# Linear attention with three of four token tiles summed over a head's places by VectorE

## The edit

The number of tiles that are summed by row rises from two to three. All that hangs on it follows: the size of `qrow` and `num`, which halves go through `reduce` or `sum_row`, the operands' order in `prefix`, the tiles that `turn_q` and `rest` handle, and the counts of the waits.

```diff
--- before.py
+++ after.py
-BY_ROW = 2
+BY_ROW = 3
```

## What the kernel has to compute

```python
q = (elu(q) + 1.0) * scale
k = elu(k) + 1.0
# per head, causal over the tokens:
num = einsum('bhlm,bhme->bhle', attn, vi) + einsum('bhld,bhde->bhle', qi, S)
den = attn.sum(-1) + einsum('bhld,bhd->bhl', qi, Z)
out = num / maximum(den, 1e-06)
return out @ W_out.T
```

## The kernel as it stood

| | before |
|---|---|
| median of three runs | 911.03 us |
| profiled execution, its time / its span | 912.19 us / 910.2 us |
| PE busy in the span | 699.8 us (77%) |
| PEld (weight loads) busy | 594.5 us (65%) |
| DVE (VectorE) busy | 712.0 us (78%) |
| ACT (ScalarE) busy | 498.5 us (55%) |
| POOL (GpSimd) busy | 540.1 us (59%) |
| 580 to 600 us: PE / DVE busy | 20.00 us / 16.84 us |
| 890 to 910 us: PE / DVE busy | 3.45 us / 3.98 us |
| `sum_row` L1117, DVE, x64 | 43.7 us busy |
| `reduce` L741, PE matmul, x512 | 63.1 us busy |

### Profiler output for the unedited kernel

The page is one execution under the profiler, slowest core; times in us unless marked ns, Lnnn a source line. Parts: engine busy times, 40 slices in busy tenths (PEclk is TensorE's granted clock), DMA queues, the critical chain, the costliest instruction groups (busy, mean ns, idle before and its releaser), DMA issues.

```text
span 910.2 us, 18789 instructions
## 1 busy us (share of the span) xinstructions
PE 699.8 (77%) x4422; PEld 594.5 (65%) x4422; DVE 712.0 (78%) x1938; ACT 498.5 (55%) x1387; POOL 540.1 (59%) x532
## 2 busy tenths in 40 slices
PE   0435553007999999399999997999999999999982
PEld 0324342006888888288888886788888888788871
DVE  5789998005888888378877775889999999999992
ACT  2758776005787787367778875244343334444322
POOL 0277777777777776727300005713777777777773
PEclk9999999999999999789999998999999999999995
DMA  8723355414666666457645554112222322322221
GB/s 249 283 77 110 105 177 188 144 49 155 199 216 205 208 205 196 153 165 212 181 154 157 156 162 143 50 27 61 76 70 72 84 72 72 86 73 72 58 72 51
DMA packets 97967, 119.31 MB, mean 131 GB/s; under 512 B 16736, under 2 KB 82656, under 8 KB 97760
## 3 DMA queue, kind: packets, MB, share of 16 engines
q1 hardware_dynamic: 80736, 82.78, 29.1%
q0 software_dynamic: 17152, 35.69, 13.3%
HBM read 58.37 MB, written 60.03 MB: 130 GB/s over the span
## 4 chain that ended last, share of the span: by engine, by line
POOL 51%; PE 23%; issue 18%; ACT 2%; DVE 2%; DMA 2%; POOLq 1%; SPq 0%; DVEq 0%; ACTq 0%
POOL expert_rows L389 27%; POOL xr L408 12%; POOL W L408 11%; PE kvb L655 5%; PE ob L665 5%; PE bank L658 5%; PE bank L648 2%; PE bank L716 1%; PE bank L719 1%; PE ob L741 1%; PE kvb L689 1%; POOL expert_rows L242 1%; DMA xres<-x 1%; DMA xin<-expert_rows 1%; PE bank L705 1%
## 5 line engine op out<-in xcount | busy, mean ns | idle before, releaser
L389 POOL DMA_INDIRECT expert_rows<-xr,sidx x256 | 253.7, 991 | 119.9 <-issue 81.7
L408 POOL DMA_INDIRECT W<-expert_out,gidx x128 | 138.4, 1081 | 149.6 <-ACT wslot L484 110.9
L408 POOL DMA_INDIRECT xr<-expert_out,gidx x128 | 139.3, 1088 | 88.2 <-issue 38.1
L1034 DVE TENSOR_SCALAR glu<-kvb,wslot 128x256 f32<-128x256 f32 x192 | 92.9, 484 | 126.1 <-PE kvb L655 125.6
L490 ACT ACTIVATE xT<-bank 128x256 f32<-128x256 f32 x192 | 75.8, 395 | 131.2 <-PE bank L648 125.7
L655 PE MATMUL kvb<-xT,wslot 128*128 128x256 f32 x384 | 119.9, 395 | 17.4 <-issue 17.4
L648 PE MATMUL bank<-cst,xin 128*128 128x128 f32 x384 | 75.3, 279 | 71.9 <-DMA xin<-expert_rows 71.7
L665 PEld LDWEIGHTS ob<-wslot,hid 128*128 128x128 f32 x768 | 112.6, 192 | 14.2 <-DVE hid L1045 0.4
L665 PE MATMUL ob<-wslot,hid 128*128 128x128 f32 x768 | 117.2, 276 | 0.0
L658 PE MATMUL bank<-xT,wslot 128*128 128x256 f32 x384 | 115.4, 383 | 0.0
L484 ACT ACTIVATE wslot<-W 128x386 f32 x192 | 102.6, 535 | 1.4 <-issue 1.4
(11 more groups left out here) (155 smaller groups left out, 1422.9 us busy)
## 6 DMA issues: line engine op xcount, KB each, us to landing
xin<-expert_rows SPq DMA_DIRECT2D x192, 128.0 KB
expert_out<-yo SPq DMA_DIRECT2D x192, 128.0 KB
expert_rows<-zeros SPq DMA_DIRECT2D x50, 128.0 KB, 2.0
W<-weights SPq DMA_DIRECT2D x1, 6176.0 KB, 18.8
spill<-xc SPq DMA_DIRECT2D x16, 320.0 KB
expert_rows<-xr,sidx POOLq DMA_INDIRECT x256, 2.2
xc<-spill SPq DMA_DIRECT2D x16, 256.0 KB, 2.8
out<-xr SPq DMA_DIRECT2D x16, 256.0 KB, 2.4
```

Of the source, the lines that this page charges most:

```text
L389: pool.indirect_dma_start(out=xs[g][:, :], out_offset=bass.IndirectOffsetOnAxis(ap=sidx[:, n:n + 1], axis=0), in_=xr[:, s * L + t * E:s * ...
L408: pool.indirect_dma_start(out=yg[s % GATHERED][:, c * E:(c + 1) * E], out_offset=None, in_=yd[s // GSEQ][:, :], in_offset=bass.IndirectOff ...
L1034: TS(glu[u][:], GLB[u][:, 0:FT], wslot[q][:, WROW - 2:WROW - 1], LIMIT, ALU.add, ALU.min).then_inc(glu_ready, 1)
```

## Expected

The prediction took VectorE, in place of TensorE, to bound the attention at 20.7 us per sequence: 12 x 0.67 - 2 = +6 us, giving 917 us, range 912.5 to 922 us.

## On the chip

Slower: a run takes 1.6% more time than it did.

The changed kernel takes 932.44 us, the median of four runs (923.32 to 938.58), the kernel before 910.74 us beside it (910.34 to 911.66). The ratio is 1.016, with a 95% interval of 1.0118 to 1.0202; it is formed from the two shorter runs alone, the two longer ones being set aside as disturbed. By the medians of all runs it is 1.024. Here the spread is part of the effect: the two shorter runs too had a lower clock (0.965 and 0.963) than any run of the kernel before. Four more runs gave 921.52, 927.34, 936.40 and 939.15 us, and as the time rose the mean granted clock fell, 0.969, 0.96, 0.955, 0.946. The kernel before stayed at 906.63 to 915.49 us with clocks of 0.974 to 0.979 in the 18 runs beside these.

A forecast was written before the change was run, and what follows sets the result against it.

The forecast's parts named there:

- VectorE's pace: Attention, sequences 2 to 13: VectorE's work rises from 19.1 to 20.5 us, plus 0.2 us wait: 20.7 us, 0.67 us more each.
- TensorE's relief: Attention, third tile: TensorE loses two halves of `reduce`, gains one transpose of queries; 1.6 us less, near 18.4 us per sequence.
- The first two sequences: Sequences 0 and 1 lack the four `finish` sums, so VectorE has room; they may gain 1 us each from shorter TensorE.
- The end of the kernel: After sequence 13 frees the places for the last gathers: sixteen gathers, the weighing and the last sums stay as they were.
- The way to 925 us: Attention: VectorE keeps all its present waits, each sequence costs 1.4 us more; held less likely than the middle.
- The way to 909 us: Attention: every VectorE wait goes, adds overlap into 20.1 us, first two sequences gain 1.5 us each; chance of faster 0.06.

## Looking back

### Why the prediction was wrong

It was a forecast of 917 us, with 912.5 to 922 us as range: slower by 6 us, since VectorE would become the limit. The kernel did become slower, but by 22 us, to 932.44 us, and most of that by a mechanism that the forecast did not have.

**VectorE's pace: right.** The prediction said that VectorE goes from 19.1 to 20.5 us of work per sequence, keeps 0.2 us of waits and so sets a pace of 20.7 us in place of 20.03. At full clock the trace shows 20.68 us, of which VectorE works 20.3, and one wait of 0.34 us. With wide products put into TensorE's wait, which held the clock at 0.99 over the attention, the kernel took 914.03 us beside 912.55 us of the kernel before (ratio 1.0021); VectorE's two further sums put alone into the kernel before made it 913.80 us for 909.94. So with the clock nearly held the cost is 1.5 to 4 us, near the forecast of 6, but that nearness is in part luck: in these two kernels the stretch from the first `pk` to the last grew by 13 us, with two pauses of VectorE and a few falls in it, and the end of the kernel gave back 8 to 10 us, which the forecast had not counted.

**TensorE's relief: taken to be harmless, and that was the step that failed.** The prediction has TensorE fall from 20.0 to near 18.4 us of work per sequence and stops there: "the limit passes from TensorE to VectorE". (Its own terms, twice 0.96 less 0.2, make 1.7 us and not 1.6; measured at full clock, TensorE is busy 19.0 us. Neither matters to a pace that VectorE sets.) It priced the products of TensorE that VectorE waits for at the full clock, as the kernel before had it (1.00 from 600 to 880 us). In the changed kernel the end of a sequence has, behind the last `prefix`, only `rest` (products of 16 and 144 columns), two halves of `reduce` (16 columns for each load of weights) and waits; `rest` lay further ahead before, and the halves of `reduce` that had lain between the products of `prefix` are gone. So this stretch grew from 2.2 to 4.1 us (from the first narrow products behind `prefix` to `CB`, the keys' products from which VectorE makes `pk`). TensorE's timeline in the changed kernel, at full clock:

```profile
659.45 0.29 PE L730 MATMUL ob<-cst,pk 128*128 128x16 f32 x2
...
663.55 1.14 PE L699 MATMUL bank<-cst,xr 128*128 128x128 f32 x8
```

Behind such a stretch the granted clock falls to 0.50 for close to 7 us in many sequences. `CB`, the sums over earlier tiles and the next `prefix` then take up to twice as long, VectorE waits 3.0 us more, and the sequence takes about 24 us in place of 20.68. Nine such sequences in the profiled execution hold 27.9 us more than at full clock, of which a pause of VectorE at the loop's turn is 2 us. That is the main cause of the measured outcome.

What shows it: with six products of 128 columns put into the last wait of a kernel that takes 948.94 us (the changed one with `rest` issued earlier, its clock falling in every sequence), the time fell to 914.03 us; with six of 16 columns, which fill the same wait for about as long, it took 938.38 to 956.05 us, median 947.34. And the longer the stretch of narrow products and waits at the end of a sequence, the lower is the mean clock of the profiled execution from 600 to 880 us:

| kernel | first narrow products behind the last `prefix`, to `CB` | mean clock | median time |
|---|---|---|---|
| before | 744.29 to 746.46, 2.2 us | 1.00 | 910 us |
| before, with VectorE's two more sums | 663.40 to 666.10, 2.7 us | 0.99 | 913.80 us |
| before, with `rest` late | 761.81 to 764.67, 2.9 us | 0.99 | 912.33 us |
| changed, without the two more sums | 643.34 to 646.86, 3.5 us | 0.95 | 903.58 us |
| changed | 659.45 to 663.55, 4.1 us | 0.90 | 932.44 us |
| changed, with `rest` early | 716.19 to 721.11, 4.9 us at half clock | 0.86 | 948.94 us |

In the last two rows the length is the same: the changed kernel too has 4.9 us where the clock has fallen, and the last one with the six wide products in its wait has 4.1 us at full clock (664.37 to 668.48 us). They differ in that the changed kernel streams the products of `rest` for 1.1 us and waits 0.3 us where the last one waits 1.46 us. So what goes with the falls is how little TensorE streams in the stretch. The kernels of the table differ in more than that, so the table is a sign and not a proof; the wide and the narrow products in one and the same wait are the test. The fourth row is short in time for another reason: its sequences take together 4.1 us more than those of the kernel before, but from the last `pk` to the end it needs 32.5 us in place of 42.4.

Of two explanations that look near, one fell and one was too short. It is not the gap of 1.24 us that the change opens ahead of the last `prefix`: filled with wide products, that gap left the kernel at 940.69 us. And it is not idle time alone, since the six narrow products made TensorE busier by the profile (275.20 of 280 us, for 273.18 with the wide ones) and did not hold the clock (0.90 for 0.99).

**The first two sequences: near.** A gain of 1 us each was forecast; they took 0.94 and 0.67 us less in the profiled execution. In a second trace of the changed kernel the first took 1.29 us less and the second, with a fall of the clock in it, 0.91 us more.

**The end of the kernel: wrong, by more than the whole forecast change.** It was taken to stay as it was, since the last gathers were said to wait for the places that sequence 13 sets free. In the trace of the kernel before, GpSimd waits once for VectorE, 30.6 us ahead of the gather at 625.9 us, and from there on issues one gather after the other to the last at 897.16 us: the rows come at GpSimd's own pace. VectorE then waits 10.4 us for them. In the changed kernel that wait nearly vanished (0.5 us in the profiled execution), because the slower sequences reach the rows when they are there; the time from the last `pk` to the end fell from 42.4 to 34.4 us. Without this, the loss would be larger. The pace also counts in more sequences than forecast: 13 of the 15 intervals between two `pk` have it and not 12.

**The rival ways.** The way to 925 us let VectorE keep its old waits; it came nearer to the number, but by a mechanism that the trace does not show, since at full clock those waits did shrink. The way to 909 us let every wait go and the additions overlap to 20.1 us; no run shows that. A fall of the clock was in no branch.

Left open: why the falls begin at another sequence in each trace, and why they then mostly go on. In the profiled execution the clock stood at 1.00 from 580 to 700 us, through several such stretches, before the first fall.

### What to carry to other kernels

When work is taken from TensorE in a kernel whose clock stands at 1.00, read what is left of it in order of time: a stretch of narrow products and waits that grew from 2.2 to 4.1 us cost 3.3 us in each sequence with a fall, far more than the 1.0 us of TensorE's time that was saved. The busy share does not show it; look at the granted clock in windows of 2 us, and at the same instructions' durations in two windows. Where TensorE is relieved to hand work to another engine, keep wide products among the narrow ones, or price the stretch behind the narrow ones at half clock as one branch of the forecast, with a wide range. And read the end of the kernel before: the wait of 10.4 us for another engine that stood there took up 8 to 10 us of the slower sequences here.

### What the runs showed of the hardware that was not expected

A TensorE that is full by the profile did not hold the clock here where its products were narrow. In the kernel before with `rest` moved behind the last `prefix`, TensorE was busy 20.00 of 20 us in a window whose clock was 0.91; with six products of 16 columns in the wait ahead of the last two `reduce` it was busy 275.20 of 280 us at 0.90. The Trainium skill, "TensorE: Matmul & The Clock Gate", section "A second HAM failure mode: psum-queue depth-cycling", tells of a kernel whose clock oscillates because TensorE idles briefly between groups of products. The kernel of 948.94 us, with a wait of 1.46 us in each sequence and a clock that went up and down in each, agrees with it; the run with the narrow products in that wait shows that taking the idle time away isn't enough when 16 columns stand in its place.

A pause of about 2 us of VectorE, put down to issue, stands at both turns of the loop over four sequences in the changed kernel, in all kernels made from it, and in the kernel before with two more sums, but neither in the kernel before nor in the one with `rest` moved late. VectorE's timeline in the changed kernel:

```profile
683.18 0.69 DVE L1155 TENSOR_TENSOR xr<-xr,W 128x512 f32<-128x512 f32 x1
685.92 1.34 DVE L1093 TENSOR_TENSOR xr<-xr,vx 128x512 f32<-128x512 f32 x2 [2.05 <-issue]
```

It is 4.2 us in two pauses; the first made its sequence 1.8 us longer than 20.68. One count goes with it: the DMA queue that the profile calls `q14 instruction` moved 66 packets in each of the eight traces with the pause and 55 in both without. That points to the loading of the loop's code, whose body the change makes longer; no run tests it.
